# Four buffers for split weights in the feed-forward stage, and raw weight loads issued behind the transposes

**Profile.** One profiled execution on the slowest core, in us unless ns is written; L12 is line 12 of the kernel. 1 busy time (PEld: TensorE's weight loads), 2 busy tenths in 40 slices (PEclk: granted clock), 3 DMA queues, 4 the chain that ended last, 5 costly groups with the idle time before them and its releaser, 6 DMA issues.

```text
span 1084.3 us, 21479 instructions
## 1 busy us (share of the span) xinstructions
PE 1063.6 (98%) x7484; PEld 709.1 (65%) x7484; DVE 799.5 (74%) x2012; ACT 740.2 (68%) x1833; POOL 185.6 (17%) x179
## 2 busy tenths in 40 slices
PE   6999999999999999999999999999999999999998
PEld 3444444446777777677777777777777777777764
DVE  7777777786777777777777777777777777776776
ACT  6856566656677777767787777777766666666662
POOL 1000202010001121222312212232000001144434
PEclk9999999999999999999999999999999999999999
DMA  7435667687778879778896897869667667868766
GB/s 276 143 77 169 161 198 199 173 254 200 174 195 212 191 174 250 178 190 209 217 238 164 221 228 163 224 181 259 158 132 201 140 148 181 230 174 221 223 164 171
DMA packets 318676, 207.66 MB, mean 192 GB/s; under 512 B 251888, under 2 KB 284912, under 8 KB 318064
## 3 DMA queue, kind: packets, MB, share of 16 engines
q1 hardware_dynamic: 295872, 179.51, 67.1%
q10 hardware_dynamic: 19344, 15.86, 4.5%
q0 software_dynamic: 3360, 11.01, 2.8%
HBM read 109.87 MB, written 34.60 MB: 133 GB/s over the span
## 4 chain that ended last, share of the span: by engine, by line
PE 89%; ACT 4%; DVE 3%; DMA 2%; issue 1%; POOL 0%; SPq 0%; DVEq 0%; ACTq 0%
PE bank L744 79%; PE bank L935 9%; ACT arena L1320 1%; DMA split_v<-w_out 1%; ACT arena L1334 1%; DMA arena<-arena 1%; POOL arena L631 0%; DMA arena<-x_dram 0%; DMA split_o<-w_out 0%; PE bank L758 0%; DVE arena L1415 0%; SPq L573 0%; DVE w_out L1431 0%; ACT w_out L1153 0%; DVE bank L1718 0%
## 5 line engine op out<-in xcount | busy, mean ns | idle before, releaser
L744 PE MATMUL bank<-XT,arena 128*128 128x256 f16 (+2 forms) x1872 | 311.8, 314 | 1.4 <-DVE arena L1534 0.7
L744 PE MATMUL bank<-arena 128*128 128x512 f16 (+2 forms) x1136 | 269.3, 377 | 0.6 <-DVE arena L1539 0.4
L744 PEld LDWEIGHTS bank<-XT,arena 128*128 128x128 f16 (+1 forms) x1872 | 179.9, 98 | 111.0 <-issue 5.7
L1320 ACT ACTIVATE arena<-bank,neg_max 128x512 f32<-128x512 f32 (+3 forms) x256 | 133.0, 525 | 130.8 <-DVE neg_max L1718 130.8
L744 PE MATMUL bank<-ST,arena 128*128 128x256 f16 x1536 | 200.0, 273 | 1.7 <-DVE arena L1655 0.8
L744 PEld LDWEIGHTS bank<-arena 128*128 128x128 f16 x1136 | 110.8, 98 | 107.1 <-issue 1.3
L744 PEld LDWEIGHTS bank<-ST,arena 128*128 128x128 f16 x1536 | 148.5, 98 | 24.8 <-ACT arena L1275 3.4
L1718 DVE CUSTOM_DVE_ANT_0 bank<-bank,mask 128x512 f32<-128x512 f32 (+3 forms) x256 | 118.2, 517 | 31.5 <-PE bank L744 31.3
L1735 DVE SCALAR_TENSOR_TENSOR arena<-arena,inv_sum 128x512 f16<-128x512 f32 (+3 forms) x256 | 126.2, 555 | 6.6 <-ACT arena L1334 4.2
L1334 ACT ACTIVATE arena<-arena,inv_sum 128x512 f16<-128x512 f32 (+3 forms) x256 | 122.7, 556 | 0.0
L935 PE MATMUL bank<-arena,V 128*128 128x512 f16 x756 | 113.4, 299 | 1.7 <-DMA arena<-arena 1.2
(11 more groups left out here) (132 smaller groups left out, 1535.0 us busy)
## 6 DMA issues: line engine op xcount, KB each, us to landing
arena<-split_qk SPq DMA_DIRECT2D x64, 896.0 KB, 5.4
w_in<-attn_w_dram SPq DMA_DIRECT2D x64, 256.0 KB, 4.3
split_qk<-w_out ACTq DMA_DIRECT2D x28, 256.0 KB, 3.8
arena<-ffn_w_dram SPq DMA_DIRECT2D x8, 768.0 KB, 4.6
arena<-x_dram SPq DMA_DIRECT2D x20, 256.0 KB, 4.4
split_qk<-w_out SPq DMA_DIRECT2D x18, 256.0 KB, 5.0
parked_silu<-arena ACTq DMA_DIRECT2D x4, 1024.0 KB, 4.3
arena<-split_o SPq DMA_DIRECT2D x4, 1024.0 KB, 6.7
```

Source lines behind the costliest of these rows:

```text
L744: mm = nc.tensor.matmul(out, stationary(a, k), moving(b, k), start=first and n == 0 and i == 0, stop=last and n == len(tiles) - 1 and i == ...
L1320: e = nc.scalar.activation(probs[:, at:at + width], SC[b_][:, col:col + width], ACT.Exp, bias=neg_max[:, i:i + 1], scale=-1.0, accum_out=r ...
```

**Timings so far.**

| | us |
|---|---|
| Median of 3 runs (lowest to highest) | 1086.27 (1084.76 to 1087.21) |
| The profiled execution: time / span | 1086.55 / 1084.3 |
| TensorE busy | 1063.6 (98% of the span) |
| VectorE busy | 799.5 (74%) |
| ScalarE busy | 740.2 (68%) |
| GpSimd busy | 185.6 (17%) |
| Time of packets on the hardware queue q1, share of 16 DMA engines | 67.1% |

**Task.**

```python
xn = _layernorm(x, axis=-1)                      # x: 4 x 512 x 512
# attention: W_Q, W_K, W_V (16, 512, 128), W_O (16, 128, 512)
q = jnp.einsum('bpd,hde->bphe', xn, W_Q) + b_Q   # k, v likewise
scores = jnp.einsum('bqhe,bkhe->bhqk', q, k) / ATTN_SCALE
attn = jax.nn.softmax(jnp.where(causal, scores, IGNORE), axis=-1)
z = jnp.einsum('bkhe,bhqk->bqhe', v, attn)
s = jnp.einsum('bqhe,hed->bqd', z, W_O) + b_O
# feed-forward: gate_w, up_w (1408, 512), down_w (512, 1408)
g = jnp.einsum('th,ih->ti', xf, gate_w) * gate_s
u = jnp.einsum('th,ih->ti', xf, up_w) * up_s
out = jnp.einsum('ti,hi->th', _silu(g) * u, down_w) * down_s
x = x + s * _silu(out)
```

**Change tried.** In the feed-forward stage the 44 splits go round four buffers in place of two; the two new ones are the tiles Q (high and low part, now one tile) and K, which attention writes first. Two waits are added on ScalarE, ahead of the first write to Q and the first write to the upper half of K, for the stores out of these buffers. In attention, SyncE issues the raw weight loads of a slot behind the two transposes of the unit; the stores stay ahead of them.

```diff
--- before.py
+++ after.py
@@ -74,7 +74,7 @@
 FFN_SPLITS = sum(len(SLOT_SPLITS[i % SLOTS][1]) for i in range(FFN_SLOTS))
 ROWS_FREE_SLOT = UNIT_SLOTS + T // P + LAG + 1
 THREE_ROWS = sum(len(SLOT_SPLITS[i % SLOTS][1]) for i in range(ROWS_FREE_SLOT))
-OUT_OF = [n % 2 if n < FFN_SPLITS else (n - FFN_SPLITS) % 3 if n < THREE_ROWS else (n - THREE_ROWS) % 4
+OUT_OF = [(0, 4, 1, 5)[n % 4] if n < FFN_SPLITS else (n - FFN_SPLITS) % 3 if n < THREE_ROWS else (n - THREE_ROWS) % 4
           for n in range(len(SPLIT_ORDER))]
 B11, B21, B22, T1, T3, T2, T4 = range(7)
 V_ORDER = [B11, B21, T2, T3, T1, T4, B22]
@@ -227,8 +227,10 @@
         XS = [v_hi_lo[:, part * TT * D:(part + 1) * TT * D].rearrange("p (t d) -> p t d", t=TT) for part in (0, 1)]
         third = v_hi_lo[:, 2 * TT * D:2 * TT * D + 2 * 3 * 512].bitcast(F32)
         FFN_IN = [part.rearrange("p (w n) -> p w n", w=3) for part in (ffn_in[:, :3 * 512], ffn_in[:, 3 * 512:], third)]
-        Q = [sb(f"Q_{n}", [P, S], F16) for n in ("hi", "lo")]
-        K = [sb(f"K_{n}", [P, S], F16) for n in ("hi", "lo")]
+        q_hi_lo = sb("Q", [P, 2 * S], F16)
+        k_hi_lo = sb("K", [P, 2 * S], F16)
+        Q = [q_hi_lo[:, part * S:(part + 1) * S] for part in (0, 1)]
+        K = [k_hi_lo[:, part * S:(part + 1) * S] for part in (0, 1)]
         w_in = sb("w_in", [P, 4, 512], F32)
         w_out = sb("w_out", [P, 2 * 2 * 512], F16)
         ident = sb("ident", [P, P], F32)
@@ -238,7 +240,8 @@
         ffn_scales = sb("ffn_scales", [P, 2 * MT], F32)
         b_o_rows = sb("b_o_rows", [P, D], F32)
         down_rows = sb("down_rows", [P, D], F32)
-        W_OUT = [w_out[:, 0:1024], w_out[:, 1024:2048], down_rows[:].bitcast(F16), b_o_rows[:].bitcast(F16)]
+        W_OUT = [w_out[:, 0:1024], w_out[:, 1024:2048], down_rows[:].bitcast(F16), b_o_rows[:].bitcast(F16),
+                 q_hi_lo[:], k_hi_lo[:]]
         ones = sb("ones", [P, 1], F32)
         first_exp = sb("first_exp", [P, 1], F32)
         lo_abs = w_out[:, 0:3 * 512]
@@ -333,7 +336,7 @@
         w_sum = sem("w_sum")
         w_hi = sem("w_hi")
         w_lo = sem("w_lo")
-        w_stored = [sem(f"w_stored{i}") for i in range(4)]
+        w_stored = [sem(f"w_stored{i}") for i in range(6)]
         qk_loaded = sem("qk_loaded")
         wv_loaded = [sem(f"wv_loaded{i}") for i in range(3)]
         wo_loaded = sem("wo_loaded")
@@ -477,13 +480,17 @@
                 sp.wait_ge(w_lo, n + 1)
                 sp.dma_start(split_to(g, j, e), split_from(g, j, e)).then_inc(w_stored[OUT_OF[n]], 16)
 
-            def weight_traffic(slot):
+            def store_slot(slot):
 
                 g, i = divmod(slot, SLOTS)
                 j, splits = SLOT_SPLITS[i]
-                if slot >= FFN_SLOTS:
-                    for e in splits:
-                        store_w(g, j, e)
+                for e in splits:
+                    store_w(g, j, e)
+
+            def load_slot(slot):
+
+                g, i = divmod(slot, SLOTS)
+                j, splits = SLOT_SPLITS[i]
                 if i in SLOT_LOADS:
                     sp.wait_ge(w_lo, nth_split(g, j, splits[-1]) + 1)
                     if i in SLOT_SUMS:
@@ -492,7 +499,7 @@
                         load_w(4 * g + j + 1, b)
 
             def wait_stored(splits):
-                for b in range(4):
+                for b in range(6):
                     if b in OUT_OF[:splits]:
                         sp.wait_ge(w_stored[b], 16 * OUT_OF[:splits].count(b))
 
@@ -550,7 +557,7 @@
                     if m == 8 and c < B - 1:
                         turn_rows(2 * c, XT, c + 1)
                     if slot < FFN_SLOTS:
-                        weight_traffic(slot)
+                        load_slot(slot)
                     if m == 2:
                         sp.wait_ge(xs_hi, TT * 2 * c)
                         sp.wait_ge(xs_lo, TT * 2 * c)
@@ -583,8 +590,10 @@
                 if (u + 3) % (T // P) == 0 and u + 3 < NU:
                     load_wv((u + 3) // (T // P), 2)
                 if LAG < u <= LAST_SLOT_UNIT + 1:
-                    weight_traffic(UNIT_SLOTS + u - 1)
+                    store_slot(UNIT_SLOTS + u - 1)
                 transpose_probs(u)
+                if LAG < u <= LAST_SLOT_UNIT + 1:
+                    load_slot(UNIT_SLOTS + u - 1)
                 if u == 2:
                     load_wo(0)
                 if (u + 4) % (T // P) == 0 and u + 4 < NU:
@@ -1263,6 +1272,8 @@
 
 
             def first_query_hi(n):
+                if n == 0:
+                    act.wait_ge(w_stored[4], 16 * OUT_OF.count(4))
                 act.wait_ge(sum_ok, 3 * n + 1)
                 nc.scalar.activation(halves(Q[0], 0), sums[:, 0], ACT.Copy).then_inc(q_hi, 1)
 
@@ -1277,6 +1288,8 @@
                 nc.scalar.activation(sums[:, 2], halves(KB, 0), ACT.Identity, bias=bias_of(1, n)).then_inc(p7_ok, 1)
 
             def second_key_hi(n):
+                if n == 0:
+                    act.wait_ge(w_stored[5], 16 * OUT_OF.count(5))
                 act.wait_ge(sum_ok, 3 * n + 2)
                 nc.scalar.activation(halves(K[0], 1), sums[:, 2], ACT.Copy).then_inc(k_hi, 1)
 
```

**Predicted.** TensorE, busy for 98% of the span, was taken as the bound. Buffers 1.2 us plus load order 0.8 us gave 2.0 us off 1086.3, or 1084.3 us, with a range of 1082.6 to 1087.0 us.

**After the run.** Change in run time: -0.34%.

The kernel got faster by more than was forecast: 1081.86 us (1080.49 to 1084.65, 15 runs) against 1086.0 us of the kernel before beside it (1084.06 to 1088.89, 15 runs), a ratio of 0.9966 with a 95% interval of 0.9957 to 0.9975. The profiled execution took 1081.86 us, its span 1079.7 us.

A forecast was written before the change was run, and what follows sets the result against it.

The forecast's parts named there:

- the ceiling: Whole kernel: at most 2.9 us (0.27%) could come off, from TensorE's listed waits of 1.7 us and 1.2 us.
- ScalarE's 15 us of waiting for stores: Whole kernel, mostly feed-forward: up to 11.7 + 3.5 us of waits for free split-weight buffers removed, hardly any setting the end.
- waits of TensorE for activations in the feed-forward stage: Feed-forward stage: 0.7 + 0.6 + 0.4 = 1.7 us listed, of which 1.2 us was counted as gain from the buffers.
- transposed probabilities in attention: Attention: TensorE's listed wait of 1.2 us, the bound on the gain from moving the raw loads; 0.8 us counted.
- The two new waits of ScalarE: On the last stores out of Q and K: should find the stores already landed.
- The strongest counter-case: About 17 loading units: late raw loads stall scaling, TensorE loses some 0.2 us each, 1089.7 us; slower by over 0.2%: 0.08.
- The order of the raw loads: Attention: raw loads behind the transposes, counted as 0.8 us off, bounded by TensorE's 1.2 us wait.
- a shorter queue: Attention, such as at 427.9 us: moved loads shorten the queue, where issue took 3.35 us and transposes 6.45 us.

**Why the prediction was wrong.**

The prediction took 2.0 us off and called 2.9 us the ceiling; 4.1 us came off, to 1081.86 us, below its range of 1082.6 to 1087.0 us.

**Direction and places: right.** It said that TensorE bounds the kernel, that most of ScalarE's 15 us of waiting for stores is hidden, and that gains can only come from a few waits of TensorE for activations in the feed-forward stage and for transposed probabilities in attention. Both places are where most of the time went: 2.26 and 1.49 us of the 4.6 us between the two profiled executions. The two new waits of ScalarE, ahead of the first writes to Q and K, cost nothing: no store is named as what it waited for. The strongest counter-case, raw loads that land late and stall ScalarE's scaling, did not come: they land after a median of 3.4 us (4.3 before), and ScalarE's waits at the scaling stayed small (2.4 us in all after, 3.4 before).

**The step that failed: the listed waits as a ceiling, and then only part of them.** The prediction held that what the change can win is bounded by the waits that TensorE's list names, 1.7 us in the feed-forward stage and 1.2 us in attention, and it counted 1.2 and 0.8 us of them. The two places gave 3.75 us in the traces of the kernels before and after, above the 2.9 us.

The main cause of the gain is ScalarE's wait for free buffers. With two buffers ScalarE waited 15.9 us for stores in the feed-forward stage and VectorE 13.8 us for ScalarE's splits, their work for the hidden layer came late, and TensorE stood; with four buffers neither wait is listed. Chunks 2 to 4 of the feed-forward stage then took 190.34 us (190.45 once) in all five executions with four buffers throughout, two of them with the raw loads left in their old place, against 191.19 to 193.36 us in four with two buffers. The mean gain is 2.0 us; the prediction counted 1.2 us and allowed 1.7. Three things were mis-sized:

1. More of the waiting went than was counted: of the 1.7 us in the list 1.5 us, and 0.2 us stayed.
2. A wait cost more than the list says. Between the traces before and after, the stage lost 1.58 us of idle time and also 0.68 us of busy time, for the same matmuls. Consecutive matmuls start 0.22 us apart while one alone is shown for 0.39 us, so up to 0.17 us of each stop is hidden under the tail of the matmul ahead of it. Three stops of TensorE, between 176 and 182 us of the trace before, went; they make 0.5 us of the 0.68, an estimate from these rows, and what is left may be stops too short to be listed. The Trainium skill, in "Perfetto Trace Analysis", section "Identifying the Most-Contended Engine", says that the busy share of matmuls is a poor measure of how near the limit a kernel is, because they are pipelined; these traces agree, with 190.67 against 189.99 us of busy time for equal work.
3. One trace is one sample. The loss to the two buffers lay between 0.8 and 3.0 us (191.19 and 193.36 against 190.34) in four executions, so the waits of one execution are not a bound.

**The order of the raw loads** was put at 0.8 us. The traces before and after showed 1.49 us. Over all executions, the eight units that end with unit 13, whose transposes came late in the kernel before, took 102.94 to 103.84 us with the raw loads ahead of that unit's transposes and 102.32 to 102.78 us with them behind: 0.9 us in the mean. So this term was nearly right. It is one unit's: with the loads moved in unit 13 alone the stretch was as short (102.32 us) as with all of them moved (102.33 us). It is the unit in which, just ahead, the last loads of split V weights, a load of Q and K weights and two stores had been issued. The prediction spoke of a shorter queue, but the raw loads did not hold up the start of the transposes' issue: it began 16.6 us after the same matmul in both kernels. What grew was the time from issue to landing, 6.4 to 7.7 in place of 5.6 to 6.3 us (medians of 6.7 to 7.1 us in the four executions with the loads ahead, 5.2 to 6.2 us in the six with them behind), while the raw loads, issued up to 3.3 us ahead and landing after a median of 7.2 us, were in flight. The Trainium skill, in "DMA: Bandwidth & Descriptors", section "Issuing engines are not separate DMA queues", has transfers of all issuers run on the same DMA engines and interleave with each other; these rows fit that. They do not show how much of the delay is such sharing and how much is a place behind the loads on the one queue (q1) that carries both; no run separated the two.

**What adds up and what stays open.** With the order alone the kernel gained 0.06% and 0.09% (0.7 and 1.2 us by medians), which fits the 0.9 us of the traces. With the buffers alone it gained 0.13% twice, 1.4 us: the stage's 2.0 us less 0.6 us at the end of the program, which took 19.4 to 19.5 in place of 18.8 us in both traces of that kernel. The whole change, whose end is not longer, should thus gain 2.0 + 0.9 = 2.9 us; by the ratios it gained 3.7 and 3.8 us (4.1 and 3.8 by medians), with intervals that reach down to 2.7 and 2.5 us. About 1 us is not explained, and it may be noise in part. The start of the program, ahead of anything that the change touches, took between 66.6 and 69.1 us in the ten executions and may hold it (66.7 us in both executions of the whole change, 67.4 us before); no run isolated that, and one trace of a kernel cannot say whether its start is short as a rule. Four buffers for only the 11 splits of one row of slots, where the waits are densest, gave 191.07 us for the stage, within 0.2 us of one execution with two buffers, so which waits for buffers count most is open too.

**What to carry to other kernels.**

Where the main engine is 98% busy, as here, the waits in its list can be a lower estimate of what their removal brings: add the tail of one pipelined instruction for each (0.17 us here), and look at more than one execution, since waits on transfers come and go. Measure such a change as the length of a stretch between two instructions that both kernels have; here the feed-forward stretch repeated within about 0.1 us once the waits were gone, while whole runs of one kernel spread over 4 us. A buffer that another stage uses only later is a remedy without further memory for a producer that waits for its own stores, even if the engine looks far from critical (ScalarE was busy for 68% of the span).

**What the hardware showed that was not expected.**

The end of a program can change with an edit far from it. Four executions of three kernels that differ from the whole change only in SyncE's program order, or in that and in which buffers the splits use, had a transfer of instructions in the last 6 us, and their end took 19.2 to 19.5 in place of 18.8 to 18.9 us. In three of them it ran beside the last output stores, and the last store landed after 3.0 to 3.1 us in place of 2.4 us; in the fourth it came after the last store, so it is not shown that the transfer is the cause.

Apart from this, the time from the start to chunk 2 varied by 2.5 us between executions (66.6 to 69.1 us) with the same instructions issued there. In the three latest starts (68.1 to 69.1 us) the chain that ended last runs through the first load of feed-forward weights, which took 6.9 to 7.4 us to land; where the same load stands in the chain ahead of starts of 66.75 and 67.10 us, it took 5.7 and 6.0 us.
